# Reordering the keys' and values' conversions in the first half of a key/value stage

## The edit

Only the first pass is touched. Tiles 0 and 1: the values' bias is seeded into the accumulator ahead of the matmuls, as in later tiles, instead of being added behind them by VectorE; VectorE's keys' low halves come ahead, and one values' low half goes between the steps on the edges. Tiles 2 to 7: ScalarE takes the keys' high half first in the tile and the seed and the high half of the normalised tile later; VectorE takes the keys' low half between deviation and normalisation (in tile 3 ahead of both, behind a count), and the values' low half ahead of the last count; GpSimd takes one group ahead of its part of the deviation. Cut to its core:

```diff
 # GpSimd
-                first = groups[:2] if isinstance(t, int) and (h, t) == (0, 2) else []
+                ahead = h == 0 and not (isinstance(t, int) and t >= T - 2)
+                first = groups[:2 if isinstance(t, int) and t == 2 else 1] if ahead else []
 # TensorE
-            pe.wait_ge(S["kv_low"], 1)
-            node_unit(1, 0, proj[0], S["kv_full"], fresh_w=True)
-            pe.wait_ge(S["kv_low"], 2)
-            node_unit(1, 1, proj[1], S["kv_full"])
+            pe.wait_ge(S["kv_seed"], 1)
+            node_unit(1, 0, proj[0], S["kv_full"], fresh_w=True, seeded=True)
+            pe.wait_ge(S["kv_seed"], 2)
+            node_unit(1, 1, proj[1], S["kv_full"], seeded=True)
 # ScalarE, tiles 0 and 1
-            first_high(0, 0)
-            first_high(1, 0)
+            first_high(0)
+            first_seed(1, proj[0], bv_b)
+            first_high(1)
+            first_seed(2, proj[1], bv_b)
             half_high(2, 0, 1)
-            first_high(0, 1)
-            act.activation(proj[0][:, :], bk_b[:, 0:HALF], ACT.Copy, ...)
-            first_high(1, 1)
+            first_v_high(0)
+            first_seed(3, proj[0], bk_b)
+            first_v_high(1)
+            first_seed(4, proj[1], bv_b)
             half_high(3, 1, 1)
-            act.activation(proj[1][:, :], bv_b[:, 0:HALF], ACT.Copy, ...)
 # ScalarE, a tile
+                if ahead:
+                    k_high(s, par)
+                    for g in beside_k:
+                        after_group(*g)
+                    seed(s + 1, h, 0)
+                    if not first_counts:
+                        half_high(t + 2, par, t2 + 1)
+                    for g in beside_v[:-1]:
+                        after_group(*g)
+                    v_high(s, par)
+                    after_group(*beside_v[-1])
+                    seed(s + 1, h, 1)
+                    if first_counts:
+                        half_high(t + 2, par, t2 + 1)
+                    return
                 for g in beside_k:
                     after_group(*g)
-                if h == 0 and not first_counts and not (fixed and t >= T - 2):
-                    half_high(t + 2, par, t2 + 1)
                 k_high(s, par)
 # VectorE, tiles 0 and 1
-            first_bias(0, 0)
-            deviation(2, 0, 1)
+            first_bias(0)
             first_low(0, 0)
             weight_low(1, 1)
-            first_bias(1, 0)
+            first_bias(1)
+            deviation(2, 0, 1)
+            first_low(1, 0)
             normalise(2, 0)
-            first_low(1, 0)
...
             half_low(2, 0)
+            first_low(0, 1)
...
-            first_bias(0, 1)
             deviation(3, 1, 1)
-            first_low(0, 1)
-            first_bias(1, 1)
+            first_low(1, 1)
             normalise(3, 1)
-            first_low(1, 1)
 # VectorE, a tile (tile 2, then the others)
                     deviation(t + 2, par, t2 + 1)
+                    v_low(s, par)
                     normalise(t + 2, par)
                     count(*beside_v[-1])
-                    v_low(s, par)
...
                 if ahead:
+                    late = fixed and t == 3
+                    if late:
+                        count(*beside_k[0])
+                        k_low(s, par)
                     deviation(t + 2, par, t2 + 1)
-                for g in beside_k[:-1]:
-                    count(*g)
-                if ahead:
+                    if not late:
+                        k_low(s, par)
                     normalise(t + 2, par)
-                for g in beside_k[-1:]:
+                    if not late:
+                        count(*beside_k[0])
+                    count(*beside_v[0])
+                    half_low(t + 2, par)
+                    v_low(s, par)
+                    count(*beside_v[1])
+                    return
+                for g in beside_k:
                     count(*g)
                 k_low(s, par)
-                if ahead:
-                    half_low(t + 2, par)
```

More of the change, by code:

```diff
@@ L529, in tile @@
                 groups = kv_groups(h, t, par)
-                first = groups[:2] if isinstance(t, int) and (h, t) == (0, 2) else []
+                ahead = h == 0 and not (isinstance(t, int) and t >= T - 2)
+                first = groups[:2 if isinstance(t, int) and t == 2 else 1] if ahead else []
                 for g, i in first:
                     after_group(g, i)
-                if h == 0 and not (isinstance(t, int) and t >= T - 2):
+                if ahead:
                     inverse_deviation(t + 2)
@@ L706, in tile @@
                 beside_k, beside_v = kv_halves(h, t, kv_groups(h, t, par))
-                pe.wait_ge(S["kv_seed"], 2 * s - 3)
+                pe.wait_ge(S["kv_seed"], 2 * s - 1)
                 if h == 0:
@@ L716, in tile @@
                     kv_product(h, t - 1, 1 - par)
-                pe.wait_ge(S["kv_seed"], 2 * s - 2)
+                pe.wait_ge(S["kv_seed"], 2 * s)
                 node_unit(2 * h + 1, t, proj[1], S["kv_full"], beside_v, fresh_w=(h == 1 and fixed and t == 0), seeded=True)
@@ L1032, in block_high, with first_high, first_v_high, first_seed @@
                 act.activation(g_w[name][:, :, 0, :], g_raw[raw_at], ACT.Copy, scale=W_UP).then_inc(SG["gw_hi"], 1)
[L1034 to L1038, removed]
+            def first_high(s):
+                act.wait_ge(S["kv_bias"], s + 1)
+                act.activation(k_half[s][0], in_heads(proj[s]), ACT.Relu).then_inc(S["kv_hi"], 1)
+            def first_v_high(s):
+                act.wait_ge(S["kv_full"], s + 3)
+                act.activation(v_half[s][0], in_heads(proj[s]), ACT.Copy, scale=1.0 / (X_UP * W_UP)).then_inc(S["kv_hi"], 1)
+            def first_seed(n, o, bias):
+                act.wait_ge(S["kv_low"], n)
+                act.wait_ge(S["bias_in"], 48)
+                act.activation(o[:, :], bias[:, 0:HALF], ACT.Copy, scale=X_UP * W_UP).then_inc(S["kv_seed"], 1)
             def k_high(s, par):
@@ L1065, in _ @@
             weight_high(1, 1)
-            first_high(0, 0)
-            first_high(1, 0)
+            first_high(0)
+            first_seed(1, proj[0], bv_b)
+            first_high(1)
+            first_seed(2, proj[1], bv_b)
             half_high(2, 0, 1)
-            first_high(0, 1)
-            act.wait_ge(S["kv_low"], 3)
-            act.wait_ge(S["bias_in"], 48)
-            act.activation(proj[0][:, :], bk_b[:, 0:HALF], ACT.Copy, scale=X_UP * W_UP).then_inc(S["kv_seed"], 1)
-            first_high(1, 1)
+            first_v_high(0)
+            first_seed(3, proj[0], bk_b)
+            first_v_high(1)
+            first_seed(4, proj[1], bv_b)
             half_high(3, 1, 1)
-            act.wait_ge(S["kv_low"], 4)
-            act.activation(proj[1][:, :], bv_b[:, 0:HALF], ACT.Copy, scale=X_UP * W_UP).then_inc(S["kv_seed"], 1)
             def one_hot_src(g, i):
@@ L1100, in tile @@
                 i = weights_beside(h, t)
+                s = T * h + t
+                first_counts = fixed and (h, t) == (0, 2)
+                ahead = h == 0 and not (fixed and t >= T - 2)
+                last = fixed and s == 2 * T - 1
+                next_half = 1 if fixed and t == T - 1 else h
+                if ahead:
+                    k_high(s, par)
[12 more added lines that the diff above has]
+                    return
                 for g in beside_k:
                     after_group(*g)
[L1103 to L1106, removed]
-                if h == 0 and not first_counts and not (fixed and t >= T - 2):
-                    half_high(t + 2, par, t2 + 1)
                 k_high(s, par)
@@ L1115, in tile @@
                     after_group(*g)
-                if first_counts:
-                    half_high(t + 2, par, t2 + 1)
                 if i:
@@ L1390, in weight_sum, with first_bias @@
                 dve.tensor_tensor(g_raw[o], g_raw[minuend], g_raw[subtrahend], ALU.subtract).then_inc(SG["w_sum"], 1)
-            def first_bias(s, j):
-                dve.wait_ge(S["kv_full"], 2 * j + s + 1)
+            def first_bias(s):
+                dve.wait_ge(S["kv_full"], s + 1)
                 dve.wait_ge(S["bias_in"], 48)
-                dve.scalar_tensor_tensor(proj[s][:, :], proj[s][:, :], 1.0 / (X_UP * W_UP), (bk_b, bv_b)[j][:, 0:HALF],
+                dve.scalar_tensor_tensor(proj[s][:, :], proj[s][:, :], 1.0 / (X_UP * W_UP), bk_b[:, 0:HALF],
                                          ALU.mult, ALU.add).then_inc(S["kv_bias"], 1)
@@ L1402, in first_low @@
                 high, low = (k_half, v_half)[j][s]
-                scalar, op = ((0.0, ALU.max), (1.0, ALU.mult))[j]
+                scalar, op = ((0.0, ALU.max), (1.0 / (X_UP * W_UP), ALU.mult))[j]
                 dve.scalar_tensor_tensor(low, in_heads(proj[s]), scalar, high, op, ALU.subtract).then_inc(S["kv_low"], 1)
```

## The program it belongs to

```python
xn = _layernorm(x, axis=-1)
x = x + gnn(xn, edge_index) + mix(xn)
x = x + ffn(_layernorm(x))

# in mix, over 16 heads of 64:
k = relu(split_heads(xn @ Wk + bk))
v = split_heads(xn @ Wv + bv)
context = einsum('bhld,bhkd->bhlk', q, k) / (l * DH)
attn = einsum('bhlk,bhkd->bhld', context, v)
```

## Baseline

| what | us |
|---|---|
| median of 3 runs | 718.27 (717.88 to 718.68) |
| the profiled execution | 718.1 |
| its span | 716.3 |
| PE busy in the span | 693.5 (97%) |
| DVE busy | 555.0 (77%) |
| POOL busy | 348.6 (49%) |
| ACT busy | 281.2 (39%) |
| PE waits for the seeds of ACT's line 1057, 5 times | 2.5 |

### Its profile

One profiled execution on the slowest core, in us unless ns is written; L12 is line 12 of the kernel. 1 busy time (PEld: TensorE's weight loads), 2 busy tenths in 40 slices (PEclk: granted clock), 3 DMA queues, 4 the chain that ended last, 5 costly groups with the idle time before them and its releaser, 6 DMA issues.

```text
span 716.3 us, 11734 instructions
## 1 busy us (share of the span) xinstructions
PE 693.5 (97%) x3794; PEld 350.8 (49%) x3794; DVE 555.0 (77%) x1041; ACT 281.2 (39%) x476; POOL 348.6 (49%) x443
## 2 busy tenths in 40 slices
PE   5998999999999999999999999999999999999996
PEld 2444444444555554566654444444444444446752
DVE  6978787888666788887898765869977778775866
ACT  5244546675554556556323334440100000007541
POOL 3765757988666778874447440011111111114127
PEclk9999999999999999999999999999999999999999
DMA  9825331565000000000000005153321132100607
GB/s 342 263 60 118 75 66 30 177 204 209 0 0 0 1 1 1 0 2 1 1 1 0 1 1 179 56 177 67 103 73 54 49 85 67 35 12 1 104 1 286
DMA packets 51749, 52.02 MB, mean 73 GB/s; under 512 B 35459, under 2 KB 36491, under 8 KB 51697
## 3 DMA queue, kind: packets, MB, share of 16 engines
q1 hardware_dynamic: 51696, 51.35, 24.6%
HBM read 37.96 MB, written 5.12 MB: 60 GB/s over the span
## 4 chain that ended last, share of the span: by engine, by line
PE 72%; DVE 11%; issue 7%; POOL 5%; ACT 2%; DVEq 1%; POOLq 1%; DMA 1%; SPq 0%; ACTq 0%
PE bank L903 14%; PE bank L658 13%; PE bank L846 12%; PE bank L779 12%; PE bank L734 11%; PE bank L957 4%; DVE counts L1497 2%; POOL hot_src L514 2%; DVE mem L1365 2%; DVE mem L1652 2%; PE bank L985 2%; PE bank L640 2%; PE bank L838 1%; POOL counts L502 1%; DMA mem<-in_x 1%
## 5 line engine op out<-in xcount | busy, mean ns | idle before, releaser
L658 PE MATMUL bank<-mem 128*128 128x512 f16 x960 | 223.9, 381 | 4.0 <-ACT bank L1057 2.5
L514 POOL TENSOR_SCALAR hot_src<-iota_p,src_col 125x128 bf16<-125x128 bf16 x252 | 191.3, 774 | 14.5 <-issue 14.5
L658 PEld LDWEIGHTS bank<-mem 128*128 128x128 f16 (+1 forms) x960 | 89.5, 98 | 101.6 <-issue 5.9
L1497 DVE TENSOR_TENSOR counts<-bank,counts 128x120 f32 x328 | 92.3, 282 | 46.8 <-PE bank L640 8.4
L903 PE MATMUL bank<-mem 128*128 128x512 f16 (+1 forms) x504 | 105.5, 369 | 0.0
L734 PE MATMUL bank<-mem 128*128 128x512 f16 (+2 forms) x576 | 105.1, 339 | 0.0
L779 PE MATMUL bank<-mem 128*128 128x512 f16 x420 | 92.3, 379 | 0.0
L846 PE MATMUL bank<-mem 128*128 128x512 f16 x400 | 88.0, 379 | 0.0
L903 PEld LDWEIGHTS bank<-mem 128*128 128x128 f16 x504 | 49.3, 98 | 53.6 <-issue 0.3
L734 PEld LDWEIGHTS bank<-mem 128*128 128x128 f16 (+1 forms) x576 | 55.3, 98 | 41.3
L597 POOL TENSOR_TENSOR cols<-cols 128x1 f32<-128x1 f32 x10 | 5.5, 555 | 138.9 <-DVE cols L1846 138.9
(11 more groups left out here) (196 smaller groups left out, 879.6 us busy)
## 6 DMA issues: line engine op xcount, KB each, us to landing
mem<-in_x SPq DMA_DIRECT2D x18, 512.0 KB, 3.8
out_x<-mem SPq DMA_DIRECT2D x9, 512.0 KB
mem<-in_L_mix_Wk SPq DMA_DIRECT2D x4, 1024.0 KB, 9.5
mem<-in_L_mix_Wv SPq DMA_DIRECT2D x4, 1024.0 KB, 8.6
mem<-in_L_mix_Wq SPq DMA_DIRECT2D x4, 1024.0 KB, 5.1
mem<-in_L_gnn_W SPq DMA_DIRECT2D x4, 1024.0 KB, 8.3
mem<-in_L_mix_Wo SPq DMA_DIRECT2D x4, 1024.0 KB, 6.4
mem<-in_L_ffn_w_down SPq DMA_DIRECT2D x4, 352.0 KB, 3.0
```

What stands on the lines that cost most here:

```text
L514: pool.tensor_scalar(hot_src[0:EC, i, c, :], iota_p[0:EC, :], src_col[0:EC, i, c:c + 1], None, ALU.is_equal).then_inc(S["hot_src_ready"], 1)
L658: last = pe.matmul(o[:, :], xT[:, a * K + k, bass.ds(t * P, P)], w16[i][:, k, b, :], start=(at == 0 and not seeded), stop=(at == len(parts ...
L1497: dve.tensor_tensor(window, agg[i][:, k * WC:(k + 1) * WC], window, ALU.add).then_inc(S["adj_added"], 1)
```

## On the chip

Run time went down by 0.97%.

The changed kernel takes 711.49 us (median of 4 runs, 710.97 to 712.0) against 718.09 us (717.88 to 718.68) for the kernel before, run beside it: a ratio of 0.9903, 95% interval 0.9891 to 0.9914; by the medians it is 6.6 us. The profiled executions differ by 7.1 us (710.97 against 718.1; spans 709.2 and 716.3).

A forecast was written before the change was run, and what follows sets the result against it. TensorE was taken to pace the kernel, held back by VectorE in the first pass. Stalls of 6.3 less 2.5 staying, plus 0.8 ahead of tile 2, gave 4.6 us, less 0.4 behind tile 8: 714.1 us, between 712.5 and 716.6.

The forecast's parts named there:

- VectorE holds TensorE back: First pass: VectorE's 12.41 us loop in tile 4 delays TensorE, whose work per tile is 11.44 us.
- the move of the keys' low half into the wait for GpSimd: Tiles 2 to 7: with ScalarE starting sooner, VectorE's loop falls to about 11.4 us; TensorE almost without stalls from tile 5.
- 6.3 us of stalls in tiles 3 to 8: First pass: of 2.9 + 3.4 us stalls, 2 us stay in tiles 3 and 4 and 0.5 later.
- tile 3 loses most of its 2.9 us of stalls: Tile 3, first pass: most of 2.9 us goes, as values' low half no longer follows a normalisation and a count.
- 0.8 us go ahead of tile 2's keys: Tiles 0 and 1: two bias additions leave VectorE, tile 2's key seed comes earlier, saving 0.8 of 1.0 us.
- Behind tile 8 the work is TensorE's again: After tile 8: most of the earlier gain should stay; 0.4 us is taken off.
- The strongest way to the other side: Tiles 2 to 7: first count too late for V unit's last group, 0.8 us lost per tile, ending at 723 us.

## Afterwards

### Why the prediction was wrong

The kernel was forecast at 714.1 us, 712.5 to 716.6; it took 711.49 against 718.09, in the right direction, but with 6.6 us of gain where the forecast added up to 4.2.

The main cause of the outcome: in tiles 2 to 7 TensorE waited for what VectorE brought late, and the new order takes out waits in which VectorE itself stood still, so that its loop over a tile (from one tile's deviation to the next tile's) fell below TensorE's. With the new order in tiles 2 to 7 alone, and tiles 0 and 1 as before, the kernel took 712.08 us against 718.36, 6.3 of the 6.6 us. In those tiles VectorE waited 4.1 us for GpSimd's power (ahead of the normalisation) and 1.9 us for ScalarE's high half of the keys; after the change 0.7 and 0.5. Its loop went from 12.41 to 10.97 us, where TensorE's work in a tile is 11.44. With only the keys' low half, an instruction of 0.69 us on VectorE, put back behind the normalisation and the count, the loop was 11.78 us, TensorE waited for seeds again, and the kernel took 713.13 us against 718.36; with only ScalarE's keys' high half made early, in the kernel before, it took 716.18 against 718.18.

Point by point:

- That VectorE holds TensorE back, and that the move of the keys' low half into the wait for GpSimd takes that away: right. The loop was put at 11.4 us and measured 10.97 in tile 5, so VectorE had slack to catch up with, not none. From tile 5 to tile 8 tiles take 11.44 to 11.57 us.
- That of 6.3 us of stalls in tiles 3 to 8 2.5 stay: a little too many. 1.9 us stayed, 1.7 of them in tile 4, where VectorE is still late from tile 3. The stretch from tile 2's to tile 9's start fell by 4.4 us where 3.8 were forecast.
- That tile 3 loses most of its 2.9 us of stalls because the values' low half no longer stands behind a normalisation and a count: it lost all of them, but that is only a part of the reason. With tile 2 as before on ScalarE and VectorE, tile 3 took 12.77 us instead of 11.45, 1.3 of the 2.9.
- That 0.8 us go ahead of tile 2's keys, by an earlier seed: right in size, not wholly in the reason. The keys begin 1.3 us earlier in the two traces, 0.9 in the mean of the eight kernels traced. The seed is early, but then TensorE waits 1.24 us for the edges. The change in tiles 0 and 1 alone gave 717.64 us against 718.36, in an interval (0.9982 to 1.0001) that still includes no gain.
- "Behind tile 8 the work is TensorE's again, so most of it should stay; I take off 0.4 us": this is the step that failed. It took the stretch behind for one that can only keep or lose, but TensorE still waited for VectorE there, and the stretch behind tile 9's start fell by 1.4 us (592.1 to 590.7). The forecast had 3.8, 0.8 and -0.4 us for the tiles, their start and the stretch behind; the two traces, 7.1 us apart, have 4.4, 1.3 and 1.4. So 1.8 of the 2.9 us between them lie in this step. In tiles 8 and 9 and the first two tiles of the second pass VectorE also makes the weights' low halves, two of some 2.28 us in a tile, and works late. TensorE's timeline before shows the wait:

```profile
139.20 0.37 PE L640 MATMUL bank<-hot_dst,hot_src 125*128 125x120 bf16 x4 [0.66 <-DVE counts L1497]
```

and the same group after has none:

```profile
132.58 0.38 PE L641 MATMUL bank<-hot_dst,hot_src 125*128 125x120 bf16 x4
```

VectorE's low half of tile 9's values shows how late it is; before and after:

```profile
140.86 0.68 DVE L1417 SCALAR_TENSOR_TENSOR mem<-bank,mem 128x512 f16<-128x512 f32 x1
```

```profile
133.98 0.69 DVE L1439 SCALAR_TENSOR_TENSOR mem<-bank,mem 128x512 f16<-128x512 f32 x1
```

Before, it begins 5.1 us after TensorE began the next tile (135.78), after the change 4.0 us (129.99). VectorE already begins the first of the weights' low halves earlier, 2.8 us ahead of tile 9's start (118.54) instead of 2.0 (124.21), and in both kernels it waits 1.1 us there for ScalarE; before and after:

```profile
122.23 2.41 DVE L1365 SCALAR_TENSOR_TENSOR mem<-mem 128x2048 f16<-128x2048 f32 x1 [1.10 <-ACT mem L1013]
```

```profile
115.73 2.29 DVE L1387 SCALAR_TENSOR_TENSOR mem<-mem 128x2048 f16<-128x2048 f32 x1 [1.10 <-ACT mem L1014]
```

ScalarE takes this high half of the weights behind the keys' high half of tile 8, and that behind the seed that waits for VectorE's low half of tile 7's values. With the values' low half ahead of the last count, the seed comes 2.8 us after tile 8's start (107.09) instead of 5.5 (112.48). Before, ScalarE is then late for the keys' high half (the second row), which follows with no wait; after, ScalarE is ready and waits for TensorE's keys. ScalarE's timeline before:

```profile
117.94 0.60 ACT L1057 ACTIVATE bank<-mem 128x512 f32<-128x512 f32 x1 [3.55 <-DVE mem L1417]
...
119.20 0.58 ACT L1044 ACTIVATE bank<-bank 128x512 f32<-128x512 f32 x1
```

and after:

```profile
109.91 0.60 ACT L1068 ACTIVATE bank<-mem 128x512 f32<-128x512 f32 x1 [1.29 <-DVE mem L1439]
...
112.69 0.58 ACT L1055 ACTIVATE bank<-bank 128x512 f32<-128x512 f32 x1 [1.43 <-PE bank L659]
```

With only the values' low half put back behind the last count of tiles 3 to 7, 0.8 of the 1.4 us were lost again (591.5 us), though tiles 2 to 8 themselves took but 0.1 us more: the seed came 4.8 us after tile 8's start, and VectorE's keys' low half in tile 8 waited 0.54 us for ScalarE, where in the changed kernel it doesn't wait. A loop below TensorE's isn't what this part needs: with only the keys' low half put back, and the loop at 11.78 us, the stretch behind tile 9's start took 590.5 us. Over the eight traces it takes 590.5 to 590.7 us in the four kernels in which the values' low half of tile 7 stands ahead of the last count, and 591.5 to 592.2 in the four in which it stands behind. The way through ScalarE was read from the traces, not tried by itself, and where the other 0.6 us come from stays open.

- The strongest way to the other side, the first count too late for the last group beside the values, ending at 723 us: that wait came, but once, 0.57 us in tile 4, while VectorE was still late; with a loop of 10.97 us it doesn't return.

The single moves don't add up to the 6.3 us one by one (about 1.9 for ScalarE's, 1.6 to 2.1 for the keys' low half, 0.8 to 1.1 and 1.1 to 1.4 for the values' low half in tile 2 and in tiles 3 to 7, both with intervals that overlap that of the changed kernel). How the rest is shared among them stays open.

### What to carry to other kernels

When another engine works in program order beside TensorE, compare its whole loop, waits included, with TensorE's: the place of one 0.69 us instruction, in or out of a wait for a third engine, moved the loop here from 11.78 to 10.97 us, past TensorE's 11.44. A gain in one stage is to be followed into the next one that leans on the same engines, which may give more (1.4 us here, 0.8 of it by the place of one instruction) as well as take. A wait that is removed ahead of a unit may only uncover the next (1.0 us for a seed became 1.2 us for the edges).

### What was not expected of the hardware

An instruction of VectorE took three times as long where it met GpSimd. The change moves VectorE's deviation of tile 2 later, GpSimd waits for it, and its fill of the counts' diagonal and the clearing behind that fall later too. GpSimd's clearing and VectorE's step on the edges in the timelines before:

```profile
29.89 1.81 POOL L506 MEMSET mem<- 128x2048 f16 x1
```

```profile
31.80 0.36 DVE L1459 TENSOR_SCALAR mem<-mem 128x375 int32<-128x375 int32 x1
```

and after:

```profile
30.91 1.80 POOL L506 MEMSET mem<- 128x2048 f16 x1
```

```profile
31.67 1.25 DVE L1482 TENSOR_SCALAR mem<-mem 128x375 int32<-128x375 int32 x1
```

Before, the clearing ends at 31.70, the step begins behind it and takes 0.36 us; after, it meets the clearing (until 32.71), ends at 32.92 and takes 1.25 us. It takes 1.25 or 1.26 us in all five kernels traced with the new order of tiles 0 and 1, and 0.36 in the three without. The 0.89 us lie in the chain to the edges that TensorE then waits 1.24 us for; that it would save them to take the clearing elsewhere was not tried. The Trainium skill's page "SBUF — State Buffer", section "Who interferes with whom", says that GpSimd and VectorE share a port pair, which whoever issues first holds for its whole instruction, and that a tensor_scalar can run in a mode that needs it; the trace agrees, with 1.25 us against 0.36 and an end 0.21 us behind the clearing's.

TensorE's first eight matmuls, ahead of all that the change touches, took 3.59 us before and 2.96 after, and between 2.36 and 3.60 us in the eight traces; eight matmuls of the same shape some microseconds later take 1.89. The cause wasn't looked for; starts of a kernel are best compared over several traces.
